# Early tiles, merged padding descriptors and a second store queue in a fused convolution and top-2 mixture kernel

**Trace summary.** One profiled execution on the slowest core, in us unless ns is written; L12 is line 12 of the kernel. 1 busy time (PEld: TensorE's weight loads), 2 busy tenths in 40 slices (PEclk: granted clock), 3 DMA queues, 4 the chain that ended last, 5 costly groups with the idle time before them and its releaser, 6 DMA issues.

```text
span 656.6 us, 13154 instructions
## 1 busy us (share of the span) xinstructions
PE 552.9 (84%) x3796; PEld 465.7 (71%) x3797; DVE 458.3 (70%) x1362; ACT 379.6 (58%) x1047; POOL 422.4 (64%) x439
## 2 busy tenths in 40 slices
PE   8999898888888885312999999999999999997544
PEld 6565556655555553202999999999999999996333
DVE  3489999999999988440666666666666666666555
ACT  2265555666666654411787877787877878783000
POOL 3007777777777777773577777777777777777000
PEclk8999999999999987655999999999999999998555
DMA  6799311111111111186233333333333333337996
GB/s 168 205 331 226 74 49 55 53 53 53 51 50 53 49 53 50 53 144 134 57 98 99 104 104 102 108 101 109 97 101 108 101 109 101 105 101 270 359 367 235
DMA packets 55029, 79.37 MB, mean 121 GB/s; under 512 B 11904, under 2 KB 39040, under 8 KB 55008
## 3 DMA queue, kind: packets, MB, share of 16 engines
q1 hardware_dynamic: 38464, 50.18, 26.5%
q0 software_dynamic: 13504, 27.88, 13.4%
q10 hardware_dynamic: 3040, 1.07, 1.2%
HBM read 40.69 MB, written 38.41 MB: 120 GB/s over the span
## 4 chain that ended last, share of the span: by engine, by line
PE 49%; DVE 25%; issue 8%; DMA 7%; POOL 4%; ACT 3%; SPq 2%; DVEq 1%; ACTq 0%; POOLq 0%
PE pair L1042 23%; PE pair L1050 14%; DVE acc_x L649 8%; DMA w<-result 5%; PE pair L951 4%; PE pair L1035 4%; POOL sent L403 3%; ACT h L468 2%; PE pair L942 2%; DVE mk L666 2%; DVE mk L656 2%; DVE idx L696 2%; DVE top L692 1%; DVE xpad L633 1%; POOL result L419 1%
## 5 line engine op out<-in xcount | busy, mean ns | idle before, releaser
L419 POOL DMA_INDIRECT result<-rows,acc_x x226 | 222.0, 982 | 83.2 <-issue 65.0
L403 POOL DMA_INDIRECT sent<-rows,slot x192 | 190.5, 992 | 100.8 <-issue 54.3
L857 DVE TENSOR_TENSOR acc_x<-xpad,pair 128x512 f32<-128x512 f32 x113 | 77.7, 687 | 95.1 <-ACT xpad L570 94.9
L1042 PE MATMUL pair<-xT_hi,wup_hi 128*128 128x256 f32 x452 | 138.1, 306 | 0.0
L1042 PE MATMUL pair<-xT_lo,wup_hi 128*128 128x256 f32 x452 | 128.8, 285 | 0.0
L1042 PE MATMUL pair<-xT_hi,wup_lo 128*128 128x256 f32 x452 | 128.5, 284 | 0.0
L942 PE MATMUL pair<-xpad,tap_diag 128*128 128x392 f32 x320 | 115.6, 509 | 13.9 <-DVE xpad L633 13.9
L1050 PE MATMUL pair<-wo_sb,acc_x 128*128 x904 | 118.9, 274 | 0.6 <-DVE acc_x L857 0.6
L1050 PEld LDWEIGHTS pair<-wo_sb,acc_x 128*128 128x128 f32 x904 | 110.4, 191 | 0.8 <-issue 0.8
L942 PEld LDWEIGHTS pair<-xpad,tap_diag 128*128 128x128 f32 x320 | 59.3, 193 | 60.8 <-DVE xpad L633 22.9
L570 ACT ACTIVATE xpad<-pair 128x512 f32<-128x512 f32 x113 | 67.5, 597 | 56.3 <-PE pair L1042 54.8
(11 more groups left out here) (162 smaller groups left out, 737.8 us busy)
## 6 DMA issues: line engine op xcount, KB each, us to landing
acc_x<-sent SPq DMA_DIRECT2D x113, 130.0 KB, 2.1
w<-result SPq DMA_DIRECT2D x32, 384.0 KB, 5.9
xres<-in_x SPq DMA_DIRECT2D x16, 392.0 KB, 3.8
out_x<-wo_sb SPq DMA_DIRECT2D x16, 392.0 KB, 5.2
w<-in_L_ffn_w SPq DMA_DIRECT2D x2, 2048.0 KB, 13.5
result<-rows,acc_x POOLq DMA_INDIRECT x226, 2.3
sent<-rows,slot POOLq DMA_INDIRECT x192, 2.3
sent<-padrow SPq DMA_DIRECT2D x1, 1950.0 KB, 27.6
```

What stands on the lines that cost most here:

```text
L403: g.indirect_dma_start(out=sent, out_offset=bass.IndirectOffsetOnAxis(ap=to[:, t, c:c + 1], axis=0), in_=from_[:, t, c, :], in_offset=None ...
L419: g.indirect_dma_start(out=result, out_offset=bass.IndirectOffsetOnAxis(ap=xd[:, v, h, P + 1:P + 2].bitcast(I32), axis=0), in_=yb[:, v, h, ...
L857: v.tensor_tensor(hh[:, (u - 1) % 2, :], sg[:, (u - 1) % 2, :], upP[(u - 1) % 2][:, 1, :], ALU.mult).then_inc(h_done, 1)
L1042: ins = t_.matmul(upP[k][:, c // 2, c % 2 * PAIR:(c % 2 + 1) * PAIR], wp[:, k, chunk], xp[:, k, :, :].rearrange("p h n -> p (h n)"), start ...
```

**Starting point.**

| | us |
|---|---|
| median of 3 runs | 654.05 |
| the runs | 652.09 to 654.11 |
| profiled execution | 659.52 |
| its span, first to last instruction | 656.6 |
| PE busy in the span | 552.9 (84%) |
| POOL busy | 422.4 (64%) |
| DVE busy | 458.3 (70%) |
| ACT busy | 379.6 (58%) |

**Reference program.**

```python
x = x + _L0_conv_ref(_ln_c(x), ...)        # depthwise 3x3, norm, relu, prune, 1x1, norm, relu, prune
t = _to_tokens(x)                          # 16 * 784 = 12544 tokens of 128 values
t = t + _L0_ffn_ref(_ln_t(t), ...)
x = _from_tokens(t, x)
...
gate_logits = jnp.einsum('bsd,de->bse', x, wg)
top_vals, top_idx = jax.lax.top_k(gate_logits, K)          # K = 2 of E = 16 experts
top_w = jax.nn.softmax(top_vals.astype(jnp.float32), axis=-1)
for e in range(E):
    h = jax.nn.silu(x @ w0[e]) * (x @ w1[e])               # 128 -> 256
    out = out + dense_w[..., e:e + 1] * (h @ wo[e])        # 256 -> 128
```

**Change tried.**

- The counts after image 13 are kept (`used14`). Tiles that are full by these counts are put first: the first `EARLY` = 64 entries of the table are taken from them, expert by expert. The other entries are the tiles that are left.
- SP loads the first eight tiles when the table is there and the sends of images 0 to 13 have landed; then it issues all 16 padding DMAs (ACT none); then it loads up to tile 63; only then it waits for all sends, the padding and the spare rows.
- Padding and spare rows are written with several rows of a partition next to each other in HBM: two rows a descriptor for the padding, 30 for the spare rows.
- `yb` gets memory of its own.
- In the final stage ACT issues the stores, after its last expert step; SP's fetch into a buffer waits for `ysum_done`.

```diff
+EARLY = 64
+EARLY_IMAGES = 14
...
-        yb = rows[:, :, :, :, :].rearrange("p k t c n -> p (k t c n)")[:, 0:SLOTS * 2 * P].rearrange(
-            "p (u h d) -> p u h d", u=SLOTS, h=2)
+        yb = sb("yb", [P, SLOTS, 2, P])
...
-                eng.dma_start(sent[bass.ds(at[k], PAIR), :].rearrange("(h p) c -> p h c", h=2),
+                eng.dma_start(sent[bass.ds(at[k], PAIR), :].rearrange("(p h) c -> p h c", h=2),
                               padrow[:, 2 * (first + k):2 * (first + k) + 2, :]).then_inc(pad_done, 16)
...
-            sp.dma_start(sent[EXPERTS * REGION:, :].rearrange("(t p) c -> p t c", p=P),
+            sp.dma_start(sent[EXPERTS * REGION:, :].rearrange("(p t) c -> p t c", p=P),
                          padrow[:, 0:2 * SPARE, :]).then_inc(spare_done, 16)
-            sp.wait_ge(padat_done, 1)
-            pad(sp, mybir.EngineType.SP, 0)
             sp.wait_ge(tbl_done, 1)
...
-                if not loop and s == 0:
-                    for k in range(2):
-                        sp.wait_ge(sent_done[k], 16 * TOP * (TPI * BATCH // 2 + (RTILES if k == 0 else 0)))
-                    sp.wait_ge(pad_done, 16 * EXPERTS)
-                    sp.wait_ge(spare_done, 16)
...
-            over_pairs(sp, load, lambda g, loop: load_table(mybir.EngineType.SP, 0, g, loop))
+            def load_round(g, loop):
+                at = load_table(mybir.EngineType.SP, 0, g, loop)
+                for u in range(SLOTS):
+                    load(g * SLOTS + u, g, u, loop, at)
+            for k in range(2):
+                sp.wait_ge(sent_done[k], 16 * TOP * TPI * EARLY_IMAGES // 2)
+            load_round(0, False)
+            sp.wait_ge(padat_done, 1)
+            pad(sp, mybir.EngineType.SP, 0)
+            pad(sp, mybir.EngineType.SP, EXPERTS // 2)
+            with sp.Fori(1, EARLY // SLOTS) as g:
+                load_round(g, True)
+            for k in range(2):
+                sp.wait_ge(sent_done[k], 16 * TOP * (TPI * BATCH // 2 + (RTILES if k == 0 else 0)))
+            sp.wait_ge(pad_done, 16 * EXPERTS)
+            sp.wait_ge(spare_done, 16)
+            with sp.Fori(EARLY // SLOTS, PAIRS // SLOTS) as g:
+                load_round(g, True)
...
                 for c in range(CB):
-                    sp.wait_ge(o_done, g * CB + c + 1)
-                    sp.dma_start(ov[:, bass.ds(g * CB + c, 1), :], ob[:, c:c + 1, :]).then_inc(stored[c], 16)
+                    sp.wait_ge(ysum_done, g * CB + c + 1)
                     fetch(g * CB + CB + c, c)
...
-            act.wait_ge(padat_done, 1)
-            pad(act, mybir.EngineType.Activation, EXPERTS // 2)
             act.wait_ge(tbl_done, 1)
...
             pair_step(PAIRS + LAG, (PAIRS + LAG) // SLOTS, (PAIRS + LAG) % SLOTS, False, None)
+            ov = out.rearrange("b c h w -> c b (h w)")
+            with act.Fori(0, BATCH // CB) as g:
+                for c in range(CB):
+                    act.wait_ge(o_done, g * CB + c + 1)
+                    act.dma_start(ov[:, bass.ds(g * CB + c, 1), :], ob[:, c:c + 1, :]).then_inc(stored[c], 16)
...
+                if isinstance(r, int) and r == EARLY_IMAGES - 1:
+                    v.tensor_copy(used14[:, :], usedn[:, 1, :])
...
-            tlink(v.tensor_scalar(cnt[:, 0:1], pair[0][0:EXPERTS, 0, 0:1], PAIR - 1.0, None, ALU.add))
+            v.tensor_scalar(cnt[:, 0:1], pair[0][0:EXPERTS, 0, 0:1], PAIR - 1.0, None, ALU.add)
+            tlink(v.tensor_copy(cnt[:, 1:2], pair[0][0:EXPERTS, 0, 1:2]))
...
+            v.tensor_scalar(ntb[:, 1, :], ones_bf[0:EXPERTS, :], cnt[:, 3:4], None, ALU.mult).then_inc(cnt_dve, 1)
...
+            v.tensor_copy(ends[0:EARLY, :], full_ends[0:EARLY, :])
+            v.tensor_copy(sizes[0:EARLY, :], full_sizes[0:EARLY, :])
+            v.tensor_copy(tv[0:EARLY, 6:7], pair_no[0:EARLY, :])
+            v.memset(taken[:, EXPERTS:], float(EARLY))
+            tlink(v.tensor_scalar(taken[:, 0:EXPERTS], full_ends, float(EARLY), None, ALU.min))
+            tlink(v.tensor_tensor(takes[:, :], taken[:, 1:EXPERTS + 1], taken[:, 0:EXPERTS], ALU.subtract))
+            v.tensor_tensor(tv[EARLY:, 6:7], pair_no[EARLY:, :], taken[EARLY:, 0:1], ALU.add)
+            v.tensor_tensor(ends[EARLY:, :], all_ends[EARLY:, :], taken[EARLY:, 0:EXPERTS], ALU.subtract)
+            tlink(v.tensor_tensor(sizes[EARLY:, :], all_sizes[EARLY:, :], takes[EARLY:, :], ALU.subtract))
+            tlink(v.tensor_scalar(ends[EARLY:, :], ends[EARLY:, :], float(EARLY), None, ALU.add))
+            v.tensor_scalar(tv[EARLY:, 6:7], tv[EARLY:, 6:7], float(-EARLY), None, ALU.add)
...
+            t_.matmul(pair[0][0:EXPERTS, 0, 1:2], used14[:, :], ones_bf[:, 0:1], start=True, stop=True)
...
+            for k in range(2):
+                t_.matmul(pair[1][:, k, 0:EXPERTS], ntb[:, k, :], upto[:, :], start=True, stop=True)
+                ins = t_.matmul(pair[1][:, k, EXPERTS:2 * EXPERTS], ntb[:, k, :], ident[0:EXPERTS, 0:EXPERTS],
+                                start=True, stop=True)
```

More of the change, by code:

```diff
@@ L114, in block_kernel @@
         used = sb("used", [P, EXPERTS], BF16)
+        used14 = sb("used14", [P, EXPERTS], BF16)
         usedn = sb("usedn", [P, 2, EXPERTS])
@@ L125, in block_kernel @@
         cnt = sb("cnt", [EXPERTS, 4])
-        cnti = sb("cnti", [EXPERTS, 2], I32)
-        ntb = sb("ntb", [EXPERTS, P])
+        cnti = sb("cnti", [EXPERTS, 4], I32)
+        ntb = sb("ntb", [EXPERTS, 2, P])
         tt = sb("tt", [P, 2, EXPERTS])
-        tv = sb("tv", [P, 6])
+        tv = sb("tv", [P, 8])
+        ends = sb("ends", [P, EXPERTS])
+        sizes = sb("sizes", [P, EXPERTS])
+        taken = sb("taken", [P, EXPERTS + 1])
+        takes = sb("takes", [P, EXPERTS])
         padf = sb("padf", [1, EXPERTS])
@@ L296, in _ @@
             xv = x.rearrange("b c h w -> c b (h w)")
-            ov = out.rearrange("b c h w -> c b (h w)")
             sp.dma_start(xres[:, 0, :], xv[:, 0, :]).then_inc(x_in[0], 16)
@@ L332, in load @@
                                  ).then_inc(xd_in[u], 16)
-            over_pairs(sp, load, lambda g, loop: load_table(mybir.EngineType.SP, 0, g, loop))
+            def load_round(g, loop):
[16 more added lines that the diff above has]
+                load_round(g, True)
+            at = load_table(mybir.EngineType.SP, 0, PAIRS // SLOTS, False)
+            for s in range(PAIRS // SLOTS * SLOTS, PAIRS):
+                load(s, s // SLOTS, s % SLOTS, False, at)
             sp.wait_ge(last_step, 4)
@@ L814, in _ @@
-            dve.wait_ge(tbl_pe, 1)
-            ends, sizes = pair[1][:, 0, 0:EXPERTS], pair[1][:, 0, EXPERTS:2 * EXPERTS]
-            tlink(v.tensor_tensor(tt[:, 0, :], ends, pair_no[:, :].to_broadcast([P, EXPERTS]), ALU.is_le))
+            v.tensor_scalar(cnt[:, 0:1], pair[0][0:EXPERTS, 0, 0:1], PAIR - 1.0, None, ALU.add)
+            tlink(v.tensor_copy(cnt[:, 1:2], pair[0][0:EXPERTS, 0, 1:2]))
+            tlink(v.tensor_copy(cnti[:, 0:2], cnt[:, 0:2]))
+            tlink(v.tensor_scalar(cnti[:, 2:4], cnti[:, 0:2], PAIR.bit_length() - 1, None, ALU.arith_shift_right))
@@ new lines, in _ @@
+            tlink(v.tensor_copy(cnt[:, 2:4], cnti[:, 2:4]))
+            v.tensor_scalar(ntb[:, 0, :], ones_bf[0:EXPERTS, :], cnt[:, 2:3], None, ALU.mult)
+            v.tensor_scalar(ntb[:, 1, :], ones_bf[0:EXPERTS, :], cnt[:, 3:4], None, ALU.mult).then_inc(cnt_dve, 1)
+            dve.wait_ge(tbl_pe, 1)
+            all_ends, all_sizes = pair[1][:, 0, 0:EXPERTS], pair[1][:, 0, EXPERTS:2 * EXPERTS]
+            full_ends, full_sizes = pair[1][:, 1, 0:EXPERTS], pair[1][:, 1, EXPERTS:2 * EXPERTS]
@@ new lines, in _ @@
+            v.tensor_tensor(ends[EARLY:, :], all_ends[EARLY:, :], taken[EARLY:, 0:EXPERTS], ALU.subtract)
+            tlink(v.tensor_tensor(sizes[EARLY:, :], all_sizes[EARLY:, :], takes[EARLY:, :], ALU.subtract))
+            tlink(v.tensor_scalar(ends[EARLY:, :], ends[EARLY:, :], float(EARLY), None, ALU.add))
+            v.tensor_scalar(tv[EARLY:, 6:7], tv[EARLY:, 6:7], float(-EARLY), None, ALU.add)
+            tlink(v.tensor_tensor(tt[:, 0, :], ends[:, :], pair_no[:, :].to_broadcast([P, EXPERTS]), ALU.is_le))
@@ L818, in _ @@
             tlink(v.tensor_reduce(tv[:, 0:1], tt[:, 0, :], axis=AX.X, op=ALU.add))
-            tlink(v.tensor_tensor(tt[:, 1, :], sizes, tt[:, 0, :], ALU.mult))
+            tlink(v.tensor_tensor(tt[:, 1, :], sizes[:, :], tt[:, 0, :], ALU.mult))
             tlink(v.tensor_reduce(tv[:, 1:2], tt[:, 1, :], axis=AX.X, op=ALU.add))
-            tlink(v.tensor_tensor(tv[:, 2:3], pair_no[:, :], tv[:, 1:2], ALU.subtract))
+            tlink(v.tensor_tensor(tv[:, 2:3], tv[:, 6:7], tv[:, 1:2], ALU.subtract))
@@ L825, in _ @@
             last_link = chain(dve, last_step, 0, 0)
-            last_link(v.tensor_tensor(last_f[:, 1, :], last_f[:, 0, :], ends[0:1, EXPERTS - 1:EXPERTS]
+            last_link(v.tensor_tensor(last_f[:, 1, :], last_f[:, 0, :], all_ends[0:1, EXPERTS - 1:EXPERTS]
```

(8 more changed lines are left out.)

**Estimate beforehand.** PE bound the expert stage, POOL nearly as tight; transfers bound the final stage; last sends filled the gap between. Early start 13.2 plus final stage 1.0 gave 14.2 us off the 654.05 median: 639.9, said 640, range 636 to 647.

**Effect.** New time over old: 0.9765, so faster.

The changed kernel takes **638.19 us** (median of 4 runs, 636.95 to 639.18), the kernel before 653.91 in the same comparison: ratio 0.9765 (95% interval 0.974 to 0.9789), 15.7 us faster. The forecast was 640.

The account below looks back on a forecast made before the run.

Parts of the forecast that it names:

- The table: Table of pairs' rows before the expert stage: longer by 2.6 us, ready at 290.4; bounds 1.5 to 3.3 us.
- The first load: Start of expert stage: load no longer waits for the last sends; PE starts at 293.8, 13.2 us earlier (10.0 to 14.4).
- POOL's cap: Start of expert stage: POOL, free at 303.64 after its sends, limits the early start's gain to 13.6 us.
- The padding behind the first loads: SP's 16 padding writes between loads of pairs 0 to 7 and pair 8: SP done at 308.7, cost 0.
- the merged descriptors: Padding with half the descriptors, 0.6 us a write taken; spare rows' write, 30 rows a descriptor, in the image stage: 0.
- the later waits: Expert stage: the wait for all sends and padding, now before pair 64, is long met; cost 0.
- The final stage: Stores issued by ACT, SP's fetches earlier, but DMA already full: gain 1.0 us, between a loss of 1.5 and 5.
- the final stage gives more: Rival: no idle time at 378 GB/s, stage 58 of 63 us, a gain of 5, total 636; chance 0.10.
- The slower rival: Final stage: reads and writes from two queues lower the rate, kernel 690 at 190 GB/s; chance 0.04.
- the middle give less: Rival: sends slowed beside loads and padding free POOL 3.3 us later, and it stays so; total 643.5; chance 0.20.

Follow-up runs that it names:

- padding first: Changed kernel with all 16 padding writes on SP ahead of the wait for the table: 640.25 us, ratio 0.9763; the second time 642.99 us, 0.9704.
- the early start alone: Changed kernel with the final stage of the kernel before, all else of the change in it: 643.47 us, ratio 0.9846.
- the final stage alone: Kernel before with only the final stage's change (ACT stores, fetches behind the sums): 649.53 us, ratio 0.9942.
- POOL held up: Changed kernel with four clearings of a spare tile on POOL between its last send and first scatter: 643.41 us, ratio 0.9827.
- the last comparison: Changed kernel, unchanged, run once more beside variants on one chip: 641.92 us, ratio 0.9724; the kernel before took 661.12 us there.

**Why the prediction was right, and where it was not.**

**The table** was to be ready at 290.4 and was at 291.09. 0.46 us of the difference is that the image stage's last count came later (281.98 in place of 281.52); the table itself took 2.8 us longer, forecast 2.6.

**The first load.** Register load 0.74 us (taken 0.88), the load 2.75 us to land (taken 2.1, upper end 3.4): PE starts at 294.82, a microsecond behind the forecast 293.8. Of the two ends for the register load the near one was right. That padding in flight makes the long one is not borne out: behind all 16 padding writes, merged (padding first), the same register load took 0.92 us.

**POOL's cap** was the right step: the sum said that the gain here could not pass 13.6 us and that PE's and POOL's ends "just fit". They do in the changed kernel, with 2.17 us between last send and first scatter where the prediction looked for less than 1; and where the sends end later the scatter stands 0.3 us behind them. From POOL's last send to the first fetch it was 288.6 to 290.1 us in the four profiles with the late start, 277.4 to 278.4 in the seven with the early start and the padding where the change puts it: 10 to 13 us gained, taken 13.2. The ratio of the early start alone says 10.1, the low end of the prediction's bounds.

**The padding behind the first loads, the merged descriptors, the later waits:** taken at 0, and 0. SP was through with the padding and the next table load at 307.7, forecast 308.7.

**The final stage is the step that failed.** The prediction said: "But the DMA is already full: share 1.01", and gave 1.0 us. Full it was by the share, not by the rate. The term measures 3.8 us by the ratio of the final stage alone and 4.2 to 6.9 by the stage's length (60.5 to 63.2 against 56.3). The prediction looked for 61 to 63 us there and named a change of over 3 us in that length as a sign of being wrong; this sign came. The early issue that was noted in the same paragraph ("image 15's fetch goes out at 642.7, behind image 11's addition") is what brought it. The rival "the final stage gives more", given 0.10, had the size nearly right, 58 us for the stage, measured 56.5, but by another way: no idle time at 378 GB/s, where the rate rose to 413. It was argued down with "the rate with those two queues is that of one", a comparison of two stretches that both ran behind late fetches or beside scatters; the rate could rise, and the number of queues was not what held it.

The prediction weighed a rule of the Trainium skill there ("DMA: Bandwidth & Descriptors", section "Issuing engines are not separate DMA queues"): a second issuer saves only issue time. The runs agree as far as the stage's length goes: in the new order 55.9 to 56.5 us with two issuers and 55.9 with one. What did not follow from it is that the stage would gain nothing, as the edit also moves the fetches. The Trainium skill ("DMA: Bandwidth & Descriptors", section "Where 436 GB/s comes from") puts the ceiling of the path into SBUF at 435 GB/s, and HBM's part for one core, half of what its stack gives, at about 358, which it says binds between HBM and SBUF. Here, with one core running, 413 were moved over 30 us (596 to 626 in the changed kernel), 95% of the first and over the second: the measurement decides.

So the total, 640 against 638.2, came out of a start that was 1 to 3 us too large and a final stage that was 3 to 6 too small. That the total came within 2 us is in part luck: the two errors have opposite signs. The slower rival (a rate below 296 GB/s with two queues) did not come near. The one that had the middle give less can't be told from the total, but the early start alone gave about as little as it said (10.1 us, the rival 9.9), and its mechanism, POOL later and staying so, is what the executions with late sends do. There the sends are late from the image stage on, and not through loads and padding beside the last of them, as the rival had it.

**Open:** why packets are long when fetches are issued late. In the first 15 us of the stage, where all kernels issue the same twelve transfers, every profile has 86 to 128 long ones. After that the five profiles with the late fetch have 103 to 170 more, the nine with the early fetch 0 to 15. What makes a single packet long no run here parts.

**What to carry to other kernels.**

A DMA share of 1.0 says that the queues always had something under way, not that no more could be moved: compare the GB/s of the stretch with the best stretch of the same packets before calling it full. When an edit moves a transfer to another queue, ask whether it also moves it earlier, and price the two apart. And where a second engine has no slack behind the first (here POOL at 2.55 us a pair beside PE's 2.54), the gain of an early start ends at the moment that engine comes free, whatever was removed ahead of it.

**What the runs showed of the hardware that was not expected.**

The same transfers, at a share of about 1.0, moved 349 to 372 GB/s when fetched behind the addition and 407 to 413 when fetched behind the sum, on one queue as on two.

POOL's sends have two courses in the same image stage: in nine of the fourteen profiles 6 to 10 of the 196 take over 1.1 us, in four 21 to 23, up to three in an image and in most images from the fourth on, and then the last send ends 17 to 20 us behind the table in place of 11 to 16; one lies between, with 11. Kernels with the same image stage fall on both sides (padding first: 8, and 23 the second time), so it is not the edit. Where it happens, the early start is worth less, as POOL's first scatter waits. The long ones take together 7.7 to 8.4 us more than as many of the usual 0.97 us in these four profiles, 1.7 to 3.3 in the nine. Why a send is long is open. Of the five runs of the changed kernel in the last comparison the profiled one, with 6 long sends, took 637.20 us and the other four 641 to 645; whether those four had the other course no profile shows.

POOL's scatters and PE's pairs stay in step to the hundredth over long stretches. With POOL held up, 82 of the 93 pairs from 8 to 100 have their first scatter 4.88 to 4.90 us behind the last of the pair's data. In the changed kernel it is 2.33 to 2.35 for 38 of the 43 pairs from 14 to 56; later POOL falls back, to some 3.0 from pair 80 on. Which of the two sets that pace was not tried.
